# Other engine orders between linear attention and conv1 in a ViT block

**Profiler page.** The page is one execution under the profiler, slowest core; times in us unless marked ns, Lnnn a source line. Parts: engine busy times, 40 slices in busy tenths (PEclk is TensorE's granted clock), DMA queues, the critical chain, the costliest instruction groups (busy, mean ns, idle before and its releaser), DMA issues.

```text
span 200.7 us, 3501 instructions
## 1 busy us (share of the span) xinstructions
PE 187.5 (93%) x1356; PEld 176.2 (88%) x1356; DVE 142.7 (71%) x283; ACT 114.7 (57%) x224; POOL 24.8 (12%) x28
## 2 busy tenths in 40 slices
PE   7989999999999999799999995989999999999960
PEld 7979999999999898799999995869989999999950
DVE  0668939697863566936936953989875985985993
ACT  3367679785533993761676677699586525422100
POOL 3000040504203000000001001020030200200321
PEclk9999999999999999999999999999999999999997
DMA  4955899863000000000000000000000001102032
GB/s 148 403 141 200 289 305 400 298 229 109 0 0 3 0 0 0 3 0 0 0 3 0 0 5 2 0 0 3 0 0 0 3 0 58 50 0 105 0 109 105
DMA packets 5344, 14.91 MB, mean 74 GB/s; under 512 B 720, under 2 KB 1104, under 8 KB 5328
## 3 DMA queue, kind: packets, MB, share of 16 engines
q1 hardware_dynamic: 4896, 14.29, 19.9%
q10 hardware_dynamic: 432, 0.39, 0.7%
HBM read 12.59 MB, written 2.10 MB: 73 GB/s over the span
## 4 chain that ended last, share of the span: by engine, by line
PE 74%; DVE 11%; ACT 4%; issue 4%; DMA 3%; POOL 1%; POOLq 1%; ACTq 0%; DVEq 0%
PE ps L256 16%; PE ps L258 16%; PE ps L257 16%; PE ps L309 5%; PE ps L388 3%; PE ps L390 3%; PE ps L392 3%; DMA ws_sb<-ws 3%; PE ps L414 3%; DVE xn_lo L1148 2%; PE ps L352 2%; PE ps L280 2%; PE ps L276 2%; PE ps L287 1%; DVE den L1104 1%
## 5 line engine op out<-in xcount | busy, mean ns | idle before, releaser
L615 ACT ACTIVATE xhi_ring<-x_ring 128x512 fp32r<-128x512 f32 (+1 forms) x36 | 27.1, 769 | 4.4 <-DMA x_ring<-x 3.7
L256 PE MATMUL ps<-wtok_hi,xhi_ring 128*128 128x256 f32 x96 | 27.6, 287 | 0.0
L257 PE MATMUL ps<-wtok_hi,xlo_ring 128*128 128x256 f32 x96 | 27.2, 283 | 0.0
L258 PE MATMUL ps<-wtok_lo,xhi_ring 128*128 128x256 f32 x96 | 27.1, 283 | 0.0
L615 ACT ACTIVATE xn_hi<-ps 128x512 fp32r<-128x512 f32 x24 | 13.0, 592 | 14.6 <-PE ps L309 14.6
L748 ACT ACTIVATE x_ring<-ps,vecs 128x512 f32<-128x512 f32 x16 | 11.0, 685 | 17.4 <-PE ps L258 17.4
L257 PEld LDWEIGHTS ps<-wtok_hi,xlo_ring 128*128 128x128 f32 x96 | 18.4, 192 | 0.0
L258 PEld LDWEIGHTS ps<-wtok_lo,xhi_ring 128*128 128x128 f32 x96 | 18.4, 192 | 0.0
L256 PEld LDWEIGHTS ps<-wtok_hi,xhi_ring 128*128 128x128 f32 x96 | 18.4, 192 | 0.0
L256 PE MATMUL ps<-c_hi,xhi_ring 128*128 128x256 f32 x64 | 18.0, 281 | 0.0
L258 PE MATMUL ps<-c_lo,xhi_ring 128*128 128x256 f32 x64 | 17.8, 278 | 0.0
(11 more groups left out here) (140 smaller groups left out, 539.2 us busy)
## 6 DMA issues: line engine op xcount, KB each, us to landing
x_ring<-x SPq DMA_DIRECT2D x15, 512.0 KB, 5.3
out<-h SPq DMA_DIRECT2D x8, 256.0 KB, 2.1
wtok<-conv_w SPq DMA_DIRECT2D x2, 512.0 KB, 4.1
wtok<-qkv_w SPq DMA_DIRECT2D x1, 768.0 KB, 6.8
x_ring<-x SPq DMA_DIRECT2D x2, 256.0 KB, 4.2
k<-freq SPq DMA_DIRECT2D x1, 512.0 KB, 7.8
x_ring<-chan SPq DMA_DIRECT2D x1, 512.0 KB, 4.1
v<-w SPq DMA_DIRECT2D x1, 384.0 KB, 5.7
```

Of the source, the lines that this page charges most:

```text
L256: nc.tensor.matmul(bank_ap, w_hi, m_hi_, start=first, stop=False)
L257: nc.tensor.matmul(bank_ap, w_lo, m_hi_, start=False, stop=False)
L258: return nc.tensor.matmul(bank_ap, w_hi, m_lo_, start=False, stop=last)
L615: nc.scalar.activation(dst, src, ACT.Copy).then_inc(done, 1)
```

**Old kernel.**

| what | value |
|---|---|
| median of three runs (lowest, highest) | 202.45 us (202.1, 204.14) |
| the profiled execution's own time | 202.43 us |
| its span | 200.7 us |
| mean granted TensorE clock | 0.993 |
| TensorE matmul busy | 187.5 us, 93% |
| VectorE busy | 142.7 us, 71% |
| ScalarE busy | 114.7 us, 57% |
| TensorE busy in 100 to 116 us | 16.00 of 16.00 us |
| TensorE busy in 116 to 124.7 us | 6.70 of 8.70 us |
| TensorE busy in 124.7 to 140 us | 14.29 of 15.30 us |

**Reference program.**

```python
h = einsum('bhid,oi,od->bho', x, weighted_sum, weight)          # tokens: 4 x 512 x 256
a = layernorm(h)
xn = rmsnorm(a) ; q, k, v = xn @ qkv_w.T  (16 heads of 16)
q, k = exp(-0.5 q^2), exp(-0.5 k^2)
kv = einsum('bhnd,bhne->bhde', k, v)
z = 1 / (einsum('bhnd,bhd->bhn', q, k.sum(2)) + 1e-6)
a = a + gamma * (einsum('bhnd,bhde,bhn->bhne', q, kv, z) @ proj_w.T + proj_b)
xn2 = rmsnorm(a)
h = h + a + gamma * (gelu(xn2 @ conv1_w.T + conv1_b) @ conv2_w.T + conv2_b)
out = h + real(ifft(fft(layernorm(h)) @ w)) + bias
```

**Change tried.** Four orders change. TensorE turns the q of batch 0 after both q products of batch 1 instead of between them, and ScalarE splits it after it has squared and exponentiated q of batch 1. ScalarE sums the squares of batch 1 and scales it (`square_sum2(1)`, `normalize2(1)`) after it has split the turned xn2 of batch 0, instead of before. VectorE copies the turned kv of batch 3 ahead of the lo split of xn2 of batch 0. VectorE scales q of batch 3 after `x1(2)` and the first `gelu_lo` instead of right after the denominators, and makes the lo part of g of batch 3 after the lo split of xn2 of batch 1. No instruction is added or removed.

```diff
--- before.py
+++ after.py
@@ -546,8 +546,11 @@
                 qkv(b, 3)
                 kv_proj(b - 1)
                 qkv(b, 4)
-                q_turn(b - 1)
+                if b >= 2:
+                    q_turn(b - 1)
                 qkv(b, 5)
+                if b == 1:
+                    q_turn(0)
             kv(3)
             xt2(0)
             kv_turn(3)
@@ -827,13 +830,18 @@
                 g_split(b - 1)
                 k_exp(b)
                 q_square(b, 0)
-                qz_split(b - 1)
+                if b >= 2:
+                    qz_split(b - 1)
                 q_square(b, 1)
                 q_exp(b)
-                if b >= 2:
-                    square_sum2(b - 2)
-                    normalize2(b - 2)
+                if b == 1:
+                    qz_split(0)
+                if b == 2:
+                    square_sum2(0)
+                    normalize2(0)
             xn2_split(0)
+            square_sum2(1)
+            normalize2(1)
             gelu(0, 0)
             g_split(3)
             gelu(0, 1)
@@ -1256,15 +1264,15 @@
                 layernorm1(b)
             qz_lo_split(2)
             kv_mask(3)
+            kvt_out(3)
             xn2_lo_split(0)
-            kvt_out(3)
             denominators(3)
-            scale_q(3)
             x1(2)
             gelu_lo(0, 0)
-            g_lo_split(3)
+            scale_q(3)
             gelu_lo(0, 1)
             xn2_lo_split(1)
+            g_lo_split(3)
             gelu_lo(0, 2)
             gelu_lo(0, 3)
             qz_lo_split(3)
```

**After the run.** Change in run time: -1.5%.

The changed kernel took 200.01 us (median of four runs, 199.64 to 200.09); the kernel before took 202.6 us (median of four runs, one of them made beside the changed kernel; 202.1 to 204.14). The ratio is 0.9846, 95% interval 0.9808 to 0.9885: 1.5% faster. The span of the profiled execution went from 200.7 to 198.3 us.

A forecast was written before the change was run, and what follows sets the result against it. TensorE was taken to set the end, standing still only four times in the changed stretch. The terms -1.08 - 2.07 - 0.94 + 1.2 sum to -2.9 us, giving 199.5 us, between 198.7 and 201.1.

The forecast's parts named there:

- The wait at the first q turn is worth 1.08 us: TensorE's q turn of batch 0: one more q product ahead fills its wait for VectorE's scaling; term -1.08 us.
- The wait of 2.07 us goes: TensorE ahead of conv1 of batch 0: ScalarE splits xn2 first, so VectorE's lo half is done about 120.3; term -2.07 us.
- The third wait, 0.94 us, goes: TensorE ahead of conv1 of batch 1: denominators of batch 3 start 3.5 us sooner, q scaled behind gelu_lo; term -0.94 us.
- ScalarE's load ahead of the fourth gelu gives 1.2 us back: Fourth gelu of batch 0 at about 131.5 makes conv1's second tile of batch 1 wait 0.8 to 1.2 us; term +1.2.
- The sum, 2.9 us: All four terms together: -2.9 us, carried to the end, as TensorE hardly waits afterwards.
- The first gelu is delayed by 3 us: Strongest way to slower: batch 1 work behind ScalarE's split delays the first gelu 3 us, later conv1 tiles hang on ScalarE; slower 0.03.

**Why the prediction was right, and where it was off.**

The prediction said 199.5 us (198.7 to 201.1), faster by over 1%; the kernel took 200.01 us against 202.6. The direction, the places of the waits and the main mechanism were right; the sizes and one of the reasons were not.

The main cause: TensorE sets the end, and it waited 2.07 us for the split of xn2 of batch 0, which ScalarE took up only after it had summed and scaled batch 1, and 1.08 us at the turn of the q of batch 0, for VectorE's scaling of it. With ScalarE's order alone changed, the kernel took 201.07 us; with the first q turn alone moved, 201.45 us. By marks on TensorE's timeline these are 1.41 and 1.30 us less, and the whole change is 2.72 us less.

- "The wait at the first q turn is worth 1.08 us": the place was right, the size too small. It was worth 1.30 us. The idle time of a row is not all that a wait costs: in an unbroken row the records overlap (they last 0.39 us and start 0.23 us apart), and the first one after a wait lasts 0.50 us. From start to start the waits here cost 0.16 to 0.29 us more than their idle time.
- "The wait of 2.07 us goes": it did, and TensorE gained 2.36 us there: it turned xn2 of batch 0 1.00 us sooner than before and made the projection behind the first conv1 tile 3.36 us sooner.
- "The third wait, 0.94 us, goes, since the denominators start sooner and since q is scaled behind the first gelu_lo": its idle time went, but only 0.87 us came back of the 1.2 us that it cost from start to start: 1.97 us from the turn to conv1 before, 1.08 us after, and 0.79 us for such a pair that waits for nothing. The second half of the reason was wrong. With VectorE's list as before and all else changed, the kernel took 199.75 us, and the marks lie 99.87 us apart in both. With only ScalarE's order changed the pair already took 1.07 us, so that order closed this wait by itself.
- "ScalarE's load ahead of the fourth gelu gives 1.2 us back": the mechanism was right, the term was mis-sized. A wait of 0.79 us at the second conv1 tile of batch 1 and one of 0.43 us at attention of batch 3 came, 1.22 us of idle time by the rows, but from start to start they cost 0.95 + 0.72 = 1.67 us, and 0.13 us more was lost up to the end. With 1.6 us of ScalarE's work moved behind that gelu both waits were gone, and the kernel still took 199.94 us: a wait of 0.32 and one of 1.36 us came in their place. In that order ScalarE also stood idle 1.40 us for the power that GpSimd makes of those sums, so it is open whether another order would have won the 1.8 us back.
- The sum, 2.9 us, against 2.72 us: the gains were taken some 0.4 us too small and the give-back some 0.6 us too small. The two errors nearly cancel, and that the sum is off by 0.2 us only is luck. The profiled execution also lost 0.29 us in the loading stage, ahead of all that changed.
- "The first gelu is delayed by 3 us", the way to a slower kernel, did not come: it came 1.64 us sooner.
- What the prediction did not see at all: in many executions a lower clock follows the wait of 2.07 us. Of 30 runs of the kernel before, 18 took about 204 us and not 202.4. With the wait lengthened to 4.57 us all four runs took 206.5 us or more, and the profile shows a granted clock of 0.50 behind it. With only VectorE's order changed, which keeps the wait, one such longer execution was profiled: the granted clock was 0.50 right after the wait, and 1.60 us were lost there. Of 16 runs of the four kernels without this wait (the changed one, ScalarE's order alone, the change without VectorE's part, and the change with the square sums of batch 2 behind the fourth gelu) not one was longer than its fellows by more than 0.5 us; twelve of these 16 were made beside 13 runs of the kernel before, of which 10 were longer. So the change is worth 2.4 us against the shorter executions and about 4.0 us against the longer.

**What to carry to other kernels.**

On an engine that sets the end, read the gain of a removed wait from start to start of its instructions, not from the idle time alone: here it was 0.16 to 0.29 us more per wait. When work is moved out of the way of one wait, add up what now stands ahead of the next thing that the same engine owes (here gelu, behind 4.4 us of sums, power and scaling and a table load); moving it on again is a new change with its own bill (here ScalarE then stood idle 1.40 us for GpSimd, and the wait came back further on). Run an old kernel often enough to see whether its times fall into groups: one wait of 2 us on TensorE may cost nearly twice its length.

**What the runs showed of the hardware that was not expected.**

A single idle time of 2.07 us on TensorE, between stretches in which it was fully busy, can be followed by half the granted clock. In the profile of the kernel before and in that with the first q turn alone, the same wait of 2.07 us was followed by a granted clock of 1.00; in that of VectorE's order alone it was 0.71 in 124 to 126 us, 0.50 in 126 to 128 us and 0.94 in 128 to 130 us, and 1.60 us were lost. Of the kernels that keep the wait, the one before had the longer time in 18 of 30 runs, the one with the first q turn alone in 4 of 10, the one with VectorE's order alone in 5 of 10; the kernel with the wait at 4.57 us had a mean clock of 0.987 or less in all four. The four kernels whose waits between 80 and 180 us were all of 1.36 us or less had no such run in 16. What decides whether one execution has it was not tried. Lengthening the wait and taking it away both moved the counts, so the link is shown; that the longer executions of the kernel before lost their time at this very wait is inferred from the profiles of the two other kernels (1.60 us lost in each, and the two groups are 1.6 us apart) and from the counts; no longer execution of that kernel itself was profiled.

The Trainium skill ("TensorE: Matmul & The Clock Gate", "Part 1: The HAM clock gate") says that the clock of TensorE has two levels, 1.2 and 2.4 GHz, and that the level follows how busy the engine has been. On the levels the traces agree: the windows show 0.50 and 1.00, and values between them only where a window spans a change. On the fall they agree in part: where the clock fell, TensorE had stood idle just before, but the same 2.07 us left it at 1.00 in two other profiles.

The table load ahead of the first gelu took 1.28 us in every trace. The Trainium skill ("ScalarE activation tables: per-element evaluation and per-set limits", "What a function is on this engine") gives 1283 ns for one, and the traces agree.
